# Sorted experts: tiles gathered by token lists, in place of rows scattered to memory

## The diff under test

The scatter to memory, the blanked table and its read back go. Phase 3 now stores x, with its mean and its two roots beside each row (260 numbers), to memory in the order of the tokens, in four stores, one after each group of four batches. Phase 4 transposes, squares and routes four batches at a time. It turns the place of every token into two one-hot matrices (row in the tile, tile) whose product on TensorE, with token numbers as one factor, gives for each tile the list of its tokens. An indirect transfer gathers each tile's rows by that list; the tile is then normed by VectorE, and GpSimd adds its residual. The list also says where the tile's results are scattered to. The loops over tiles are unrolled.

```diff
 # phase 3, SyncE
-        sp.wait_ge(blanked, 2)
-        sp.dma_start(t["rows_by_place"].rearrange("(t p) d -> p t d", p=P),
-                     blank.unsqueeze(1).to_broadcast([P, MT, PLACE_ROW])).then_inc(t["zeroed"].sem, 16)
...
+        for g in range(NG):
+            sp.wait_ge(rt_up, 8 * (g + 1))
+            sp.dma_start(t["x_rows"][g * GB * S:(g + 1) * GB * S, :].rearrange("(b s) d -> s b d", b=GB),
+                         x_ext[:, g * GB:(g + 1) * GB, :]).then_inc(t["rows_out"], 16)
 # phase 3, ScalarE
-            else:
-                act.wait_ge(t["zeroed"].sem, 16)
 # phase 4, SyncE
+        sp.wait_ge(made, 1)
+        sp.dma_start(cT1[:, :, 0:E1], a["centT"].rearrange("(c p) e -> p c e", p=P)).then_inc(s_in, 16)
...
-        def load(j, q):
-            sp.dma_start(xt[:, q, :], xs[bass.ts(j, P), :]).then_inc(x_in[q].sem, 16)
 # phase 4, TensorE
+        def turn_group(g):
+            for i in range(GB):
+                pe.wait_ge(nrm, GB * g + i + 1)
+                if g >= 2 and i == 0:
+                    pe.wait_ge(t_up, DC * (g - 1))
+                for c in range(DC):
+                    m = pe.transpose(ph[:, g % 2, c, i * S:(i + 1) * S], xn[:, g % 2, i, c * P:(c + 1) * P], ident[:S, :S])
+            m.then_inc(t_pe, 1)
+
+        def dots(g):
+            pe.wait_ge(t_up, DC * (g + 1))
+            if g:
+                pe.wait_ge(dt_up, g)
+            for c in range(DC):
+                for i in range(GB):
+                    m = pe.matmul(pt[i * HP:(i + 1) * HP, 0:S], cT1[:, c, :], xnT[:, g % 2, c, i * S:(i + 1) * S],
+                                  start=(c == 0), stop=(c == DC - 1))
+            m.then_inc(dotd, 1)
+
+        def turn_dots(g):
+            pe.wait_ge(dt_up, g + 1)
+            pe.transpose(py[:S, g * P:(g + 1) * P], dT[:, g % 2, :], ident[:, :]).then_inc(backd, 1)
...
+        pe.matmul(pk[:S, 0:BE], before[:, :], ohb[:].rearrange("s b e -> s (b e)"), start=True, stop=False)
+        for k in range(1, B):
+            m = pe.matmul(pk[:S, k * E1:BE], onesb[:, :], ohb[:, 0:B - k, :].rearrange("s b e -> s (b e)"),
+                          start=False, stop=(k == B - 1))
...
+        for b in range(B):
+            if b % GB == 0:
+                pe.wait_ge(onp_up, b // GB + 1)
+            m = pe.matmul(pt[:, 0:2 * MT], onP[:, b, :], idT[:, b].rearrange("s h t -> s (h t)"), start=(b == 0), stop=(b == B - 1))
 # phase 4, VectorE
+        for g in range(NG):
+            at = slice(g * GB, (g + 1) * GB)
+            dve.tensor_tensor(onP[:, at, :], negp[:, at].unsqueeze(2).to_broadcast([S, GB, P]),
+                              iotan[:, :].unsqueeze(1).to_broadcast([S, GB, P]), ALU.is_equal).then_inc(onp_up, 1)
...
+            dve.tensor_scalar(xm[:, j % 2, :], xt[:, q, 0:D], xt[:, q, D:D + 1], xt[:, q, D + 1:D + 2],
+                              ALU.subtract, ALU.mult).then_inc(lnd, 1)
...
+            dve.scalar_tensor_tensor(out=xs[:, j % 2, :], in0=xm[:, j % 2, :], scalar=xt[:, q, D + 2:D + 3], in1=scale[:],
+                                     op0=ALU.mult, op1=ALU.mult).then_inc(nrm, 1)
 # phase 4, GpSimd
-        for b in range(B):
-            pool.indirect_dma_start(out=xs, out_offset=bass.IndirectOffsetOnAxis(ap=place_i[:, b:b + 1], axis=0),
-                                    in_=rows[:, b, :], in_offset=None).then_inc(scattered.sem, 16)
...
+        def gather(j):
+            if not is_tile(j):
+                return
+            pool.indirect_dma_start(out=xt[:, j % XR, :], out_offset=None, in_=x_rows,
+                                    in_offset=bass.IndirectOffsetOnAxis(ap=from_i[:, j:j + 1], axis=0)).then_inc(x_in[j % XR], 16)
+
+        def residual(j):
...
+            pool.tensor_tensor(res[:, j % RR, :], xt[:, j % XR, 0:D], xm[:, j % 2, :], ALU.add).then_inc(res_up, 1)
+            pool.wait_ge(res_up, j + 1)
+            pool.wait_ge(nrm, B + j + 1)
+            gather(j + XR)
```

More of the change, by code:

```diff
@@ L1935, in final_roots @@
             pool.tensor_scalar(tmp[:, 0, :], var, LN_EPS, None, ALU.add).then_inc(rt_up, 1)
[L1936 to L1942, removed]
-            pool.tensor_scalar(tmp[:, 3, :], tmp[:, 2, :], RMS_EPS, None, ALU.add).then_inc(rt_up, 1)
[L1944 to L1949, removed]
+            pool.wait_ge(rt_up, 8 * g + 1)
+            pool.tensor_tensor(x_ext[:, at, D + 1], tmp[:, 0, :], half, ALU.pow).then_inc(rt_up, 1)
+            pool.wait_ge(rt_up, 8 * g + 2)
+            pool.tensor_tensor(tmp[:, 1, :], var, x_ext[:, at, D + 1], ALU.mult).then_inc(rt_up, 1)
+            pool.wait_ge(rt_up, 8 * g + 3)
+            pool.tensor_tensor(tmp[:, 2, :], tmp[:, 1, :], x_ext[:, at, D + 1], ALU.mult).then_inc(rt_up, 1)
+            pool.wait_ge(rt_up, 8 * g + 4)
+            pool.tensor_scalar(tmp[:, 3, :], tmp[:, 2, :], RMS_EPS, None, ALU.add).then_inc(rt_up, 1)
+            pool.wait_ge(rt_up, 8 * g + 5)
+            pool.tensor_tensor(x_ext[:, at, D + 2], tmp[:, 3, :], half, ALU.pow).then_inc(rt_up, 1)
+            pool.tensor_copy(x_ext[:, at, D], mv[:, g % 2, :, 0]).then_inc(rt_up, 1)
+            pool.memset(x_ext[:, at, D + 3], 0.0).then_inc(rt_up, 1)
         pool.memset(mhalf[:], -0.5).then_inc(made, 1)
@@ L1998, in phase_4 @@
     less = sb("less", [S, E1, E1])
-    kk = sb("kk", [S, E1, B * S // P])
     tj = sb("tj", [S, MT, E1])
[L2001 to L2006, removed]
+    iotan, big = sb("iotan", [S, P]), sb("big", [S, MT])
+    ids1, idhl = sb("ids1", [S, B]), sb("idhl", [S, 2, B])
+    xl, xn = sb("xl", [S, 2, D]), sb("xn4", [S, 2, GB, D])
+    sq, nx = sb("sq4", [S, 2, D]), sb("nx", [S, B])
+    xnT, dT = sb("xnT4", [P, 2, DC, GN]), sb("dT", [P, 2, S])
     dist, cand, oh = sb("dist", [S, B, E1]), sb("cand", [S, B, E1]), sb("oh", [S, B, E1])
@@ L2009, in phase_4 @@
     ohb = sb("ohb", [S, B, E1], BF16)
[L2010 to L2014, removed]
-    lt = sb("lt", [S, E1, E1])
-    passed = sb("passed", [S, MT, E1])
-    texp = sb("texp", [S, MT])
-    texp_i = sb("texp_i", [S, MT], I32)
-    place, place_i = sb("place", [S, B]), sb("place_i", [S, B], U32)
-    xt, xT = sb("xt", [P, RING, RW]), sb("xT", [P, 2, DC, P])
+    total, tb, start, end = (sb(n, [S, E1]) for n in ("total", "tb", "start", "end"))
@@ L2030, in phase_4 @@
[L2030 to L2043, removed]
@@ L2045, in phase_4 @@
-    block = ctx.enter_context(nc.Block())
[L2047 to L2062, removed]
+    pt, pz, py, pk = (psum(n, [P, 512]) for n in ("pt4", "pz4", "py4", "pk4"))
@@ new lines, in phase_4 @@
+    s_in, u_in, made = sem("s_in"), sem("u_in"), sem("made")
+    lnd, nrm, nxd, t_pe, t_up, dotd, dt_up, backd = (
+        sem(n) for n in ("lnd", "nrm", "nxd", "t_pe", "t_up", "dotd", "dt_up", "backd"))
+    v, r_pe, chosen, oh_up, tiled, onp_up, idt_up, listed, texp_up = (
+        sem(n) for n in ("v", "r_pe", "chosen", "oh_up", "tiled", "onp_up", "idt_up", "listed", "texp_up"))
+    x_in = [sem(f"x_in{q}") for q in range(XR)]
+    y_out = [sem(f"y_out{q}") for q in range(YR)]
+    res_up, up_a, up_g, thd, half_up, gated, z_pe, z_up, y_pe, y_up = (
+        sem(n) for n in ("res_up", "up_a", "up_g", "thd", "half_up", "gated", "z_pe", "z_up", "y_pe", "y_up"))
@@ L2085, in _ @@
[L2085 to L2092, removed]
+            sp.dma_start(up[:, e], a["up"][e].rearrange("(c p) n -> p c n", p=P)).then_inc(u_in, 16)
+        for q in range(YR):
+            sp.wait_ge(y_out[q], 16 * ((MT - 1 - q) // YR + 1))
@@ new lines, in turn_dots, with turn_x @@
+        def turn_dots(g):
+            pe.wait_ge(dt_up, g + 1)
+            pe.transpose(py[:S, g * P:(g + 1) * P], dT[:, g % 2, :], ident[:, :]).then_inc(backd, 1)
+        def turn_x(j):
+            if not is_tile(j):
+                return
+            pe.wait_ge(nrm, B + j + 1)
+            if j:
+                pe.wait_ge(t_up, DC * NG + j)
+            for c in range(DC):
+                m = pe.transpose(pt[:, c * P:(c + 1) * P], xs[:, j % 2, c * P:(c + 1) * P], ident[:, :])
+            m.then_inc(t_pe, 1)
@@ new lines, in half, with turn_u @@
+        def half(j, h, e, sig):
+            pe.wait_ge(t_up, DC * NG + j + 1)
+            if j >= 2:
+                pe.wait_ge(gated, j - 1)
+            for c in range(DC):
+                m = pe.matmul(ph[:, j % 2, h, :], xT[:, j % 2, c, :], up[:, e, c, h * F1:(h + 1) * F1],
+                              start=(c == 0), stop=(c == DC - 1))
+            m.then_inc(sig, 1)
+        def turn_u(j):
+            if not is_tile(j):
+                return
+            pe.wait_ge(gated, j + 1)
+            if j:
+                pe.wait_ge(z_up, j)
+            for f in range(FC):
+                m = pe.transpose(pz[:, f * P:(f + 1) * P], u[:, j % 2, f * P:(f + 1) * P], ident[:, :])
+            m.then_inc(z_pe, 1)
@@ new lines, in second, with expert @@
+        def second(j, e):
+            if not is_tile(j):
+                return
+            pe.wait_ge(z_up, j + 1)
+            if j:
+                pe.wait_ge(y_up, j)
```

(315 more changed lines are left out.)

196 lines of the change are left out of this document (40 added, 156 removed).

## The computation

```python
def _L1_ffn_ref(x, scale, centroids, up_w, down_w):
    skip = x
    xn = _rms_norm(x, scale)
    ids = jnp.argmin(_dist2(xn, centroids), axis=-1)
    out = jnp.zeros_like(x)
    for e in range(N_EXPERTS):
        h = jnp.einsum('bsd,dh->bsh', xn, up_w[e])
        a, g = jnp.split(h, 2, axis=-1)
        y = jnp.einsum('bsh,hd->bsd', a * jax.nn.silu(g), down_w[e])
        out = jnp.where((ids == e)[..., None], y, out)
    return out + skip
...
x = x + _L1_ffn_ref(_layernorm(x, axis=-1), L1_ffn_scale, ...)
```

## The kernel as it stood

| | us |
|---|---|
| time, median of 3 runs (lowest to highest) | 1068.86 (1065.23 to 1069.37) |
| profiled execution, its time and its span | 1066.08, 1064.1 |
| TensorE busy | 941.8 (89%) |
| VectorE, ScalarE, GpSimd busy | 707.7, 522.7, 458.0 |
| phase 4 from its first load to the end of the span | 865.0 to 1064.1 |

### Its profile

One profiled execution on the slowest core, in us unless ns is written; L12 is line 12 of the kernel. 1 busy time (PEld: TensorE's weight loads), 2 busy tenths in 40 slices (PEclk: granted clock), 3 DMA queues, 4 the chain that ended last, 5 costly groups with the idle time before them and its releaser, 6 DMA issues. The chain is left out here.

```text
span 1064.1 us, 23573 instructions
## 1 busy us (share of the span) xinstructions
PE 941.8 (89%) x7500; PEld 797.6 (75%) x7501; DVE 707.7 (67%) x2145; ACT 522.7 (49%) x1515; POOL 458.0 (43%) x637
## 2 busy tenths in 40 slices
PE   2999999999999789968989999999999945099997
PEld 1888888888887478956878889989988934056664
DVE  1789999999988386755456678776667757033332
ACT  1788888888888257733333343434333334012111
POOL 6576776776763457851022221123222053501111
PEclk9999999999999699988999999999999965599999
DMA  9201001001000142118930023200000044511220
GB/s 277 71 18 35 19 21 32 19 23 30 18 2 2 43 134 85 59 47 174 178 114 1 1 64 95 75 1 2 1 1 1 1 158 163 173 33 59 62 64 26
DMA packets 45181, 63.38 MB, mean 60 GB/s; under 512 B 6255, under 2 KB 35408, under 8 KB 45074
## 3 DMA queue, kind: packets, MB, share of 16 engines
q1 hardware_dynamic: 42786, 56.51, 18.8%
q0 software_dynamic: 2288, 5.52, 1.6%
HBM read 50.98 MB, written 11.95 MB: 59 GB/s over the span
## 5 line engine op out<-in xcount | busy, mean ns | idle before, releaser
L508 ACT ACTIVATE cx<-cT,nmax 112x375 f32<-112x375 f32 x256 | 153.3, 601 | 10.5 <-DVE nmax L635 7.9
L627 DVE CUSTOM_DVE_ANT_0 cT<-ps,maskf 112x375 f32<-112x375 f32 x256 | 128.0, 541 | 11.2 <-PE ps L309 10.6
L322 PE MATMUL pt<-ident,cx 112*125 112x112 f32 x768 | 122.5, 283 | 3.3 <-ACT cx L508 1.5
L322 PEld LDWEIGHTS pt<-ident,cx 112*125 112x125 f32 x768 | 100.8, 188 | 26.3 <-issue 17.3
L1926 POOL TENSOR_TENSOR tr<-hT,wihT 128x448 f32<-128x448 f32 x24 | 28.1, 1170 | 211.3 <-ACT wihT L1633 211.3
L1606 ACT ACTIVATE e<-pc,nb,kr 125x112 f32<-125x112 f32 x144 | 62.0, 442 | 53.9 <-DVE nb L1714 53.9
L2145 PE MATMUL e_ph<-e_up,e_xT 128*128 x168 | 81.5, 610 | 1.8 <-DVE e_xT L2326 1.8
L2220 ACT ACTIVATE e_th<-e_ph 128x512 f32<-128x512 f32 x21 | 12.5, 597 | 136.7 <-PE e_ph L2145 136.7
L1474 PEld LDWEIGHTS pc<-qT,cT 128*125 128x125 f32 x576 | 68.2, 189 | 3.3 <-ACT e L1606 1.2
L2391 POOL DMA_INDIRECT out_dram<-e_ysb,e_xt x21 | 20.4, 974 | 116.7 <-DVE e_ysb L2333 116.7
L1485 PE MATMUL pu<-cx,e 125*112 125x257 f32 x288 | 70.4, 381 | 0.0
(11 more groups left out here) (322 smaller groups left out, 2731.0 us busy)
## 6 DMA issues: line engine op xcount, KB each, us to landing
e_up<-in_up_dram SPq DMA_DIRECT2D x8, 1024.0 KB, 12.7
ctxT<-in_ctxT_dram SPq DMA_DIRECT2D x16, 375.0 KB, 3.0
rows<-in_ctx_dram SPq DMA_DIRECT2D x16, 375.0 KB
cx<-in_ctx_dram SPq DMA_DIRECT2D x48, 125.0 KB
cT<-in_ctxT_dram SPq DMA_DIRECT2D x16, 375.0 KB
rows_by_place<-hsq SPq DMA_DIRECT2D x1, 5386.5 KB, 44.5
e_xt<-rows_by_place SPq DMA_DIRECT2D x21, 256.5 KB, 2.7
down<-in_down_dram SPq DMA_DIRECT2D x8, 512.0 KB, 8.3
```

The source lines that it names most:

```text
L322: m = pe.transpose(pt[:KP, j % 2, kt * S:(kt + 1) * S], ex[:, i % RING, kt * KP:(kt + 1) * KP], ident[:S, :S])
L508: act.activation(ex[:, i % RING, :], sm[:, i % RING, :], ACT.Exp, bias=nmax[par][:, i % H:i % H + 1], accum_out=esum[par][:, h:h + 1]).the ...
L627: dve.tensor_tensor_reduce(sm[:, i % RING, :], ps[:S, j, 0:KEYS], maskf[par][:], 1.0, -3.4028234e38, ALU.mult, ALU.max, mx[par][:, i % H:i ...
```

## Expected

The prediction took TensorE as the limit in the expert tiles, unchanged, with savings in the work before them. 1068.9 - 17.5 (scatter) - 6 (zeroing) + 2 (routing and centroid load) = 1047 us, range 1039 to 1056.

## Measured

The edit saved 2.9% of the run time.

The changed kernel takes 1037.62 us (median; 1033.96 to 1039.72) beside 1067.97 us: a ratio of 0.9706, with an interval of 0.968 to 0.9731, 30.4 us less. The profiled executions, 1066.08 us (before) and 1039.72 us (after), differ by 26.4 us, and so do their spans (1064.1 and 1037.7 us). The traces place these 26.4 us; the rest lies between executions, and the last two experiments bear on where it comes from.

A forecast was written before the change was run, and what follows sets the result against it.

The forecast's parts named there:

- The rows no longer scattered to memory save 17.5 us: Between distances and first tile: 35.0 us with 16 scatters become 17.5 us with small VectorE steps and one gather.
- Four batches one after another cost 6.5 us a group, so the routing gets 1 us longer: Routing ahead of the tiles: dependent steps at half clock, 27 to 28 us in place of 26.4.
- ahead of the tiles TensorE only waits: Premise: TensorE limits the expert tiles, but only waits in what comes before them, where the change acts.
- The blanking store costs 6 us: A ScalarE square waits 7.7 us for the store; TensorE idles 4.5 us, then runs at clock 0.70; removal saves 6 us.
- The centroid load behind a memset and the last row store loses 1 us: A centroid load queues behind a memset and the last row store, costing 1 us.
- The added work in the tiles might stretch them: GpSimd and VectorE work added per tile might stretch 21 tiles by 1.5 us each: 1078 us; slower given 0.03.

The follow-up runs named there:

- the last two experiments: Kernel before with a zeroed buffer of its own for the blanking store: 1062.29 us beside 1071.82; kernel after, unchanged, in the same set: 1038.46 us.

## Afterwards

### Why the predicted gain came out too small

The direction was right, and so was the largest term: the main cause of the gain is that 16 transfers issued one after another became one. The time fell below the range because the routing by groups was mis-sized, with its sign: forecast 1 us longer, it became 6.1 us shorter. The sum of the prediction was 17.5 us for the scatter, 6 us for the blanking, and 2 us lost, one of them in the routing and one at the centroid load: 21.5 us won. The traces give 19.8, 6.0 and 6.1 us won, 3.7 lost at the centroids and 0.6 won in the tiles: 28.8 us. Of the 7.3 us between the two sums the routing alone is 7.1; the errors of the other terms cancel, which is luck.

- *The rows no longer scattered to memory save 17.5 us.* Right in mechanism, somewhat small. From the distances to the first tile 35.0 us passed before and 15.3 after. The main cause of the measured gain is that 16 indirect transfers, issued by GpSimd one after another every 1.245 us while TensorE waited, became one gather ahead of the first tile: with only one of the 16 left in the kernel before, that kernel took 1041.64 us in place of 1061.89. The other 20 gathers are issued behind it, and TensorE, busy for all of 20 us in the tiles, does not wait for them. The new chain was put at 17.5 us; its small steps took 10.2 us where 12 were estimated, and its gather 3.9 us where 4.5 were.
- *Four batches one after another cost 6.5 us a group, so the routing gets 1 us longer.* This step failed: a group took 4.38 us, and the routing 20.3 us in place of 26.4. The prediction set out from the sentence that ahead of the tiles TensorE only waits. In the routing it was busy for 20.81 of 26.39 us, at a granted clock of 0.50, the lower level of 1.2 GHz, so that cheaper dot products shorten it. With the centroids as weights, 32 columns wide, and four batches side by side on TensorE's columns, a group's 16 instructions take 1.02 us. With the tokens as weights again, in the kernel after, they took 3.15 us, a group 5.81 us, the routing 25.9 us, and the kernel 1043.42 us, where the kernel after is estimated at about 1037.7 us in the same set. So the dot products are nearly the whole of it. The prediction does not say what its 6.5 us are made of, so which part of them was too dear stays open. How much comes from the narrow weights and how much from the four tiles side by side, no run separates either. The Trainium skill, "TensorEngine Tiling (Array Packing)", under "Key Properties", says that different tiles can execute weight loads and matmuls in parallel. The trace is in line with it: the 16 instructions are 0.39 us each and are done in 1.02 us, while eight full-width transpositions of 0.39 us each, with as many columns, take 1.51 us.
- *The blanking store costs 6 us.* Right in the traces (phase 3 became 6.0 us shorter), but both figures come from the same trace of before, and the cost has no fixed size. What costs is a wait: ScalarE waited for the store before it could write to the buffer, and TensorE stopped for as long as the store took beyond about 40 us. It stopped 4.5 us where the store landed after 44.5 us. With a buffer of its own for the store, so that nobody waits for it, the kernel before fell from 1071.82 to 1062.29 us. With store and wait put back, the kernel after took 1039.84 us, about 2 us more than is estimated for it beside that run; in its traced execution the store landed after 40.1 us and TensorE went on. The kernel before took 1061.89, 1067.97 and 1071.82 us in three sets. The kernel after has no such wait and stayed near 1038 us (1037.62 and 1038.46).
- *The centroid load behind a memset and the last row store loses 1 us.* Right in sign and cause, too small: 3.7 us in the traces, 3.3 of them because the load took 6.12 us in place of 2.82. With the last row store issued behind it, and the memset as it was, it took 3.19 us and the kernel 1034.55 us, so the store and not the memset made the load late. The Trainium skill, "DMA: Bandwidth & Descriptors", under "Queues, rings and completion order", says that each DMA engine consumes a queue's descriptors in the order of its ring, which agrees with that run.
- *The added work in the tiles might stretch them.* It did not. GpSimd rose from 2.92 to 9.01 us and VectorE from 7.76 to 10.14 us in 20 us of tiles, TensorE stayed at 20.00, and the stage is 0.6 us shorter.

What stays open: the gain of the first timed set was 30.4 us, of the last 33.4 us, and of the traces 26.4 us, or 28.8 without the stages ahead of the change. In the set where the kernel before took 1061.89 us it is about 24 us, by the estimate for the kernel after. That the wait for the store makes up 9.5 us is shown for the last set; that it also makes the difference between the sets fits the numbers but was not shown.

### What to carry to other kernels

A run of indirect transfers that all other engines wait for cost 1.245 us of GpSimd for each one issued here: count them, and look for a form in which only the first stands ahead of the work. A wait for a long store shows in one trace as whatever it overshot its slack that time, so read the slack and the landing time, and take the wait away (another buffer) if the store itself may be late. Before you call an engine idle in a stage, read its busy time there: a stage with a low clock and many small matmuls can be limited by them. Small matmuls should be priced from rows of their own shape: with eight columns against weights 112 wide they took 0.20 us each here, with 112 columns against weights 32 wide 0.06 us, both at a granted clock of 0.50.

### What had not been expected of the hardware

The same 5.4 MB took 40.1, 41.6, 44.5 and 48.1 us to land in the traces of four kernels, the last from a buffer of its own. And a 455 KB store ahead of a load of 8 KB in the same queue made that load 2.9 us later, though the routing waited for the load alone.
